# A mixture-of-experts layer whose routed rows carry their weight, and an attention in-projection that runs two steps ahead

### What does this kernel compute?

```python
x = x + attn_a0(layernorm(x))   # 16 heads of 8, scores times a decay, latent k and v
x = x + moe(layernorm(x))       # below
x = x + attn_b0(layernorm(x))   # 32 heads of 32
x = x + moe(layernorm(x))
x = x + attn_a1(layernorm(x))   # 16 heads of 8, scores plus a position bias
x = x + ffn(layernorm(x)); x = x + linear_attention(layernorm(x)); x = x + ffn(layernorm(x))

def moe(flat):                  # 4096 tokens, 7 routed experts, hidden size 512
    out = swiglu(flat, shared)
    top_vals, top_idx = top_k(softmax(flat @ router_w.T), 2)
    top_vals = top_vals / (top_vals.sum(-1, keepdims=True) + 1e-9)
    return out + sum over both choices of top_vals[k] * swiglu(flat, routed[top_idx[k]])
```

### Which lines change?

In the in-projection the turning of a batch runs one step, and q, k and v two steps, behind the normalising, which gets two buffers; the first batch is turned ahead of the fold; q waits for the q half of `lo` only. `hi` and `lo` now lie in `eT[0]` of attention, so the wait for the stores moves from the end of the phase into attention: to SP ahead of its loop and to ScalarE and VectorE at group 2. The stack loads are issued after batches 4 and 5.

In the mixture the share of a pair travels in column 129 of its row. `route` works the shares out right behind `both`; `c1` is written straight into `xs`, and GpSimd copies `c2` over it ahead of the second scatter. `low_x` copies the shares of a slot tile as well, and `take_out` scales four blocks of 128x128 by them instead of copying 128x512. A token's row number is now p * 32 + t instead of t * 128 + p, so that a partition's four rows of a batch are one run of 2 KB in `y_slots`. At the end TensorE adds the two rows of 512 tokens in PSUM (two 128x512 f32 matmuls by the identity a batch), VectorE adds the sum to x in one operation, and the loads form a ring of three.

The diff, cut to its core:

```diff
+        self.eT_even = sb("eT_even", [P, HG, TB, S])
+        self.hi = [self.eT_even[:, r, 0:2, :].bitcast(F32R) for r in range(2)]
+        self.lo = [self.eT_even[:, r, 2:4, :].bitcast(F32R) for r in range(2)]
+        self.stored = [sem(f"stored{r}") for r in range(2)]
...
-        xn = ph.sb("xn", [P, TB, DM])
+        xn = [ph.sb(f"xn{r}", [P, TB, DM]) for r in range(2)]
...
-        hi = [ph.sb(f"hi{r}", [P, 2, S], F32R) for r in range(2)]
-        lo = [ph.sb(f"lo{r}", [P, 2, S], F32R) for r in range(2)]
+        hi, lo, stored = ahead.hi, ahead.lo, ahead.stored
...
+                        if n in (4, 5):
+
+                            if n == 4:
                                 sp.wait_ge(ahead.zeroed, 4)
-                            sp.wait_ge(stored[n % 2], 16 * 4)
-                            ahead.load_stacks(sp, g, n % 2, n - 5, 0)
...
-                for r in range(2):
-                    sp.wait_ge(stored[r], 16 * 4 * B // 2)
...
+                        wait(dve, xp_ready, st.n(0) - 2)
+                        normalise(dve, g.x_all, g.mean_var, g.rstd, st.n(0), xn[st.slot(0, 2)], xn_done)
...
+                        if st.n(1) == 1:
+                            pe.wait_ge(w_loaded, 16 * n_loads)
+                            if latent:
+                                fold()
...
+                        x_q = x if latent else xT_rev[st.slot(2, 2)]
+                        wait(pe, lo_done, 2 * (n - 1) - 1)
+                        pe.matmul(bank_q, q_w, x_q[:], start=True, stop=True).then_inc(proj_done, 1)
                         wait(pe, lo_done, 2 * (n - 1))
+                        pe.matmul(bank_k, k_w, x[:], start=True, stop=True).then_inc(proj_done, 1)
...
+        eT = [ahead.eT_even, ph.sb("eT_odd", [P, HG, TB, S])]
...
+                for r in range(2):
+                    sp.wait_ge(ahead.stored[r], 16 * 4 * B // 2)
...
+                        if kb == 0 and j == 0 and n == 2:
+
+                            for ring in range(2):
+                                act.wait_ge(ahead.stored[ring], 16 * 4 * B // 2)
...
+        def pair(b, k=None):
+
+            both_rows = stage[:].rearrange("p a w -> p (a w)")[:, (b - 1) % Y_RING * 2 * S:((b - 1) % Y_RING + 1) * 2 * S]
+            return both_rows if k is None else both_rows[:, k * S:(k + 1) * S]
...
-                for b in range(B):
-
-                    wait(sp, added, TB * (b - 1))
+                for b in range(1, B + 1):
+
+                    wait(sp, summed, b - Y_RING)
                     for k in range(2):
-                        at = (k * B + b) * S
-                        sp.dma_start(stage[:, b % 2, k * S:(k + 1) * S].rearrange("p (t d) -> p t d", t=TB),
-                                     g.y_slots[at:at + S, :].rearrange("(t p) d -> p t d", p=P)
-                                     ).then_inc(y_loaded[b % 2], 16)
+                        rows = g.y_slots[k * B * S:(k + 1) * B * S, :].rearrange("(p t) d -> p t d", t=T)
+                        sp.dma_start(pair(b, k).rearrange("p (t d) -> p t d", t=TB), rows[:, (b - 1) * TB:b * TB, :]
+                                     ).then_inc(y_loaded[(b - 1) % Y_RING], 16)
...
+                pool.memset(xs[:, :, DM + 2:ROW], 0.0).then_inc(pool_set, 1)
+                pool.iota(xs[:, :, DM].bitcast(I32), pattern=[[1, T]], base=0, channel_multiplier=T
                           ).then_inc(ids_set, 1)
...
+                pool.wait_ge(c_done, 2)
...
+                    pool.tensor_copy(xs[:, half * HALF:(half + 1) * HALF, DM + 1], c2[:, half * HALF:(half + 1) * HALF]
+                                     ).then_inc(raised, 1)
+                    pool.wait_ge(raised, 2 * (half + 1))
...
+                pe.wait_ge(h_done, C * UNITS)
+                for b in range(1, B + 1):
+                    pe.wait_ge(y_loaded[(b - 1) % Y_RING], 32 * ((b - 1) // Y_RING + 1))
+
+                    wait(pe, added, b - 2)
+                    for k in range(2):
+                        ins = pe.matmul(g.ps[:, G_BANK + b % 2, :], g.ident[:], pair(b, k), start=(k == 0), stop=(k == 1))
+                    ins.then_inc(summed, 1)
...
+                    link(dve.tensor_tensor(sm[:], m1[:], m2[:], ALU.add))
+                    link(dve.tensor_scalar(sm[:], sm[:], 1e-9, None, ALU.add))
+                    link(dve.reciprocal(sm[:], sm[:]))
+                    for c, m in ((xs[:, :, DM + 1], m1), (c2[:], m2)):
+                        dve.tensor_tensor(c, m[:], sm[:], ALU.mult).then_inc(c_done, 1)
...
+                        dve.tensor_copy(share[:, i % 4, :], xg[i % 2][:, :, DM + 1]).then_inc(share_done, 1)
...
-                        dve.tensor_copy(y_tok[u % 2][:], y).then_inc(out_taken, 1)
+                        dve.wait_ge(share_done, slot_of(u) + 1)
+                        for s in range(TB):
+                            ins = dve.tensor_scalar(y_tok[u % 2][:, s, :], y[:, s, :],
+                                                    share[:, slot_of(u) % 4, s:s + 1], None, ALU.mult)
+                            ins.then_inc(out_taken if s == TB - 1 else y_scaled, 1)
...
-                        dve.wait_ge(y_loaded[(b - 1) % 2], 32 * ((b + 1) // 2))
+                        dve.wait_ge(summed, b)
                         dve.wait_ge(out_taken, b)
-                        for tb in range(TB):
-                            t = (b - 1) * TB + tb
-                            dve.scalar_tensor_tensor(g.x_all[:, t, :], stage[:, (b - 1) % 2, tb * DM:(tb + 1) * DM],
-                                                     c1[:, t:t + 1], g.x_all[:, t, :], ALU.mult, ALU.add
-                                                     ).then_inc(first_added, 1)
-                        dve.wait_ge(first_added, TB * b)
-                        for tb in range(TB):
-                            t = (b - 1) * TB + tb
-                            dve.scalar_tensor_tensor(g.x_all[:, t, :], stage[:, (b - 1) % 2, S + tb * DM:S + (tb + 1) * DM],
-                                                     c2[:, t:t + 1], g.x_all[:, t, :], ALU.mult, ALU.add
-                                                     ).then_inc(added, 1)
+                        x = batch_of(g.x_all, b)
+                        dve.tensor_tensor(x, g.ps[:, G_BANK + b % 2, :].rearrange("p (t d) -> p t d", t=TB), x, ALU.add
+                                          ).then_inc(added, 1)
                     if b >= 2:
-                        dve.wait_ge(added, TB * (b - 1))
+                        dve.wait_ge(added, b - 1)
```

More of the change, by code:

```diff
@@ L240, in project_small @@
         fold_ready, fold_done = ph.sem("fold_ready"), ph.sem("fold_done")
-        stored = [ph.sem(f"stored{r}") for r in range(2)]
         sp_settled = ph.sem("sp_settled")
@@ L266, in step @@
                 def step(st):
-                    if st.has(1):
-                        n, r = st.n(1), st.slot(1, 2)
+                    if st.has(2):
+                        n, r = st.n(2), st.slot(2, 2)
                         sp.wait_ge(lo_done, 2 * n)
@@ L316, in fold, with turned @@
                         act.activation(dst, src, ACT.Copy).then_inc(fold_done, 1)
[L318 to L333 removed]
+                def turned(st):
+                    act.wait_ge(xp_ready, st.n(1))
+                    wait(act, proj_done, 3 * (st.n(1) - 2))
+                    ins = act.activation(xT[st.slot(1, 2)][:], bank_x, ACT.Copy)
+                    if not latent:
+                        ins = act.activation(xT_rev[st.slot(1, 2)][:], bank_rev, ACT.Copy)
+                    ins.then_inc(xT_done, 1)
+                def step(st):
+                    if st.has(1):
+                        turned(st)
+                        if latent and st.n(1) == 1:
+                            fold()
+                    if st.has(2):
+                        n, r = st.n(2), st.slot(2, 2)
+                        wait(act, stored[r], 16 * 4 * (st.use(2, 2) - 1))
                         for k, bank in enumerate((bank_q, bank_k)):
@@ L409, in attend_small @@
         e = ph.sb("e", [P, HG, TB, S])
-        eT = [ph.sb(f"eT_{r}", [P, HG, TB, S]) for r in range(2)]
+        eT = [ahead.eT_even, ph.sb("eT_odd", [P, HG, TB, S])]
         o_sb = ph.sb("o_sb", [P, S])
@@ L639, in copies @@
                             wait(dve, pv_done, n - 2)
+                        if j == 0 and n == 2:
+                            for ring in range(2):
+                                dve.wait_ge(ahead.stored[ring], 16 * 4 * B // 2)
                         dve.tensor_copy(eT[r][:, j, kb, :], g.ps[:, TR_BANK + kb, :]).then_inc(tr_read[kb], 1)
@@ L1928, in dispatch_experts @@
     WIDE = [P, T, E]
+    Y_RING = 2 * W // (2 * S)
     with Phase(nc, name) as ph:
@@ L1944, in dispatch_experts @@
         idx = ph.sb("idx", [P, 4, TB], I32)
+        share = ph.sb("share", [P, 4, TB])
         ones, before = ph.sb("ones", [P, P]), ph.sb("before", [P, P])
@@ L1975, in dispatch_experts @@
```

(5 more changed lines are left out.)

59 lines of the change are left out of this document (17 added, 42 removed).

### What does the profiler show before the change?

One profiled execution on the slowest core, in us unless ns is written; L12 is line 12 of the kernel. 1 busy time (PEld: TensorE's weight loads), 2 busy tenths in 40 slices (PEclk: granted clock), 3 DMA queues, 4 the chain that ended last, 5 costly groups with the idle time before them and its releaser, 6 DMA issues. The chain is left out here.

```text
span 4114.7 us, 57764 instructions
## 1 busy us (share of the span) xinstructions
PE 3392.2 (82%) x18344; PEld 2100.2 (51%) x18344; DVE 3022.4 (73%) x7017; ACT 2469.5 (60%) x4537; POOL 1173.2 (29%) x920
## 2 busy tenths in 40 slices
PE   4888888687955999999999995799279999857875
PEld 2555555465742555555554543577156666533433
DVE  4999999665874777777777763488458888658985
ACT  1888888534732655656555652477069999743324
POOL 1000000034421565665666663634100000000111
PEclk8999999978976999999999996899589999978877
DMA  3222221112426666667666640233232222200000
GB/s 118 51 49 47 50 41 24 29 49 99 141 96 93 85 89 83 92 84 90 84 88 84 88 63 9 77 129 122 81 93 47 33 41 46 37 27 1 0 1 27
DMA packets 215537, 265.93 MB, mean 65 GB/s; under 512 B 95632, under 2 KB 119505, under 8 KB 215110
## 3 DMA queue, kind: packets, MB, share of 16 engines
q1 hardware_dynamic: 205510, 241.25, 33.2%
q0 software_dynamic: 9728, 20.99, 1.5%
HBM read 103.36 MB, written 57.08 MB: 39 GB/s over the span
## 5 line engine op out<-in xcount | busy, mean ns | idle before, releaser
L1141 DVE TENSOR_REDUCE at_b_top<-ps 128x1 f32<-128x512 f32 x1024 | 661.6, 680 | 355.3 <-PE ps L901 354.2
L1030 ACT ACTIVATE at_b_e<-ps 128x512 f32<-128x512 f32 x1024 | 582.8, 598 | 475.3 <-PE ps L907 462.3
L573 ACT ACTIVATE at_a_e<-at_a_logits,at_a_neg_top 128x512 f32<-128x512 f32 x1024 | 656.0, 715 | 123.3 <-DVE at_a_neg_top L633 122.0
L800 POOL TENSOR_TENSOR at_b_e_pair<-at_b_e 128x1024 f32<-128x1024 f32 x256 | 603.5, 2377 | 402.7 <-PE ps L929 400.3
L497 PE MATMUL ps<-at_a_in_k,at_a_in_q 96*128 96x512 f32 x1024 | 477.0, 492 | 149.3 <-DVE at_a_clipped L601 117.6
L901 PE MATMUL ps<-at_b_k,at_b_q 96*128 96x512 f32 x1024 | 500.2, 492 | 41.8 <-DMA at_b_k<-at_b_k_hi 39.7
L566 ACT ACTIVATE at_a_eT<-ps 128x512 f32<-128x512 f32 x896 | 461.0, 588 | 0.7 <-PE ps L510 0.4
L907 PE MATMUL ps<-at_b_q,at_b_k 98*128 98x512 f32 x1024 | 427.1, 418 | 19.0 <-ACT at_b_e L1030 18.6
L629 DVE CUSTOM_DVE_ANT_0 at_a_logits<-ps,at_a_in_strip 128x512 f32<-128x512 f32 x512 | 340.5, 688 | 87.6 <-PE ps L497 35.6
L497 PEld LDWEIGHTS ps<-at_a_in_k,at_a_in_q 96*128 96x128 f32 x1024 | 185.4, 191 | 360.8 <-DVE at_a_clipped L601 207.7
L601 DVE TENSOR_SCALAR at_a_clipped<-ps 128x512 f32<-128x512 f32 x512 | 351.3, 686 | 24.0 <-PE ps L497 22.9
(11 more groups left out here) (330 smaller groups left out, 6230.6 us busy)
## 6 DMA issues: line engine op xcount, KB each, us to landing
moe_stage<-in_moe_w SPq DMA_DIRECT2D x46, 768.0 KB, 4.2
at_b_q<-at_b_q_hi SPq DMA_DIRECT2D x128, 256.0 KB, 5.7
at_b_k<-at_b_k_hi SPq DMA_DIRECT2D x128, 256.0 KB, 7.5
at_b_q<-at_b_q_lo SPq DMA_DIRECT2D x64, 256.0 KB, 7.6
at_b_k<-at_b_k_lo SPq DMA_DIRECT2D x64, 256.0 KB, 8.0
slot_rows<-empty_slots SPq DMA_DIRECT2D x44, 288.0 KB, 4.8
moe_xg<-slot_rows SPq DMA_DIRECT2D x44, 288.0 KB, 4.5
at_a_in_q<-q_hi SPq DMA_DIRECT2D x128, 64.0 KB
```

Of the source, the lines that this page charges most:

```text
L573: act.activation(e[:, j, qb, :], logits[:, j % 2, qb, :], ACT.Exp, bias=neg_top[:, j % 2, qb:qb + 1]).then_inc(exp_done, 1)
L800: pool.tensor_tensor(e_pair[:, j, :, :], e[r][:, j, 0:2, :], e[r][:, j, 2:4, :], ALU.add).then_inc(pair_done, 1)
L1030: act.activation(e[r][:, j, b, :], g.ps[:, ST_BANK + b % 2, :], ACT.Exp).then_inc(exp_done, 1)
L1141: dve.tensor_reduce(top[:, t, j, qb:qb + 1], g.ps[:, bank, :], AX_X, ALU.max).then_inc(max_done, 1)
```

### How long did it take before?

| | us |
|---|---|
| median of 3 runs (4114.18 to 4117.96) | 4114.37 |
| the traced execution, its own time | 4116.48 |
| its span | 4114.7 |
| in-projections | about 24 to 92 and 2965 to 3033 |
| mixtures | about 824 to 1226 and 2523 to 2926 |

### What did the forecast say?

The in-projection was taken as a latency loop, not an engine at its limit; projections -27.0, routing -2.1, slot units +5.6 and tails -13 sum to -36.5, taking 4116.5 traced to 4080, median 4078 us; range 4060 to 4098.

### What happened to the run time?

New time over old: 0.9895, so faster.

The changed kernel takes 4072.67 us (median of 4 runs, 4068.93 to 4075.66); the kernel before, run beside it, 4115.25 (4114.18 to 4117.96). The ratio is 0.9895, with a 95% interval of 0.9878 to 0.9912: 42.6 us less. The forecast was 4078, from a sum of -36.5. The traced execution took 4068.93 us, its span is 4067.1, 47.6 less than before. It is the shortest of the four, so a few us of this difference are scatter between executions. One f32 matmul stands as two records in the profile (x2), so the tail's 16 matmuls are 32.

The account below looks back on a forecast made before the run.

Parts of the forecast that it names:

- likeliest case: Whole kernel: the forecast itself, 4078 us, own range 4068 to 4088, chance 0.43.
- In-projection, the loop: Both in-projections: idle before the transposes goes, batch 4's stores come 10.7 us earlier in the first, 8.1 in the second.
- The hold: In-projections, batches 7 and 8: copies wait for stores slowed by stack loads, eating about 10 us of each projection's gain.
- Rival A: In-projections: no hold, a batch takes 3.3 and 4.2 us to the end; 4058 us, chance 0.20.
- The barrier: In-projection's end: store landings not waited for; attention 28.5 us after batch 4's stores, before 32.6; 4.1 gained each.
- Rival C: In-projections: the loop's gain is lost, only the barrier's 6.8 us go; 4091 us, chance 0.12.
- Routing: Mixture's routing: the five share operations hide in VectorE's wait for the counting matmuls, -1.0 us each, -2.1 in all.
- Slot units: Mixture's 22 slot units: four scalings replace one copy, 0.14 us a unit on the chain, +5.6 us in all.
- Rivals D and E: Slot units: D, no scaling hidden, 4090 us, chance 0.12; E, a PSUM scaling costs 0.68, 4144, chance 0.03.
- Tail: Mixture's end: TensorE adds the pairs, 3.6 us at the slow clock, then 0.86 a matmul; -6.5 us each, -13 in all.
- Rival B: Mixture's tail: TensorE stays at the lower clock, or slow pairs make it fall back; 4100 us, chance 0.10.

Follow-up runs that it names:

- ring of four: Changed kernel with four places instead of two for hi and lo, stack loads still behind batches 4 and 5: 4052.63 us, kernel before 4112.67.
- one store a batch: Changed kernel with four places for hi and lo, VectorE adding the tail's pairs, and one 1 MB DMA a batch for four: 4042.54 us.
- shares at the end: Changed kernel with the five small operations for the shares moved back to the end of routing: 4075.97 us, kernel before 4111.85.
- plain take-out: Changed kernel with a slot unit's output copied by one 128x512 operation, unscaled, instead of four scalings: 4069.62 us, kernel before 4114.70.

### Why was the prediction right?

It was right in the total, 4078 for 4072.67, inside even the likeliest case's own 4068 to 4088, and every mechanism of the forecast is in the trace. Sizes were off: in the traced pair the projections gave 5 us more than forecast, the slot units cost 1.5 less and the shared units gave 1 that wasn't in the sum, while the tails gave 2.8 less. That part of the misses cancelled is luck.

- *In-projection, the loop*: the stores of batch 4 were put near 49 and 2992.5 in the old trace's time. They went at 47.48, and in the second 26.0 us after the phase's first load, for 27.6 by my figure. The step mis-sized is "TensorE could run a batch every 3.27 us ... 4.16 us": it adds the last matmul's whole length, but matmuls overlap, and start to start a batch took 3.05 and 3.94. For VectorE I had taken paces, for TensorE a length. Over three batches this is 0.7 of the 1.5 and 1.6 us. The other 0.9 lie ahead of batch 1's stores, which went at 38.34 for 39.2, and in the second projection 14.2 us after the first load for 15.1: in the first, the k matmul that I had priced at 1.71 took 0.99 to the next start. That the matmul ahead of it ran at the lower clock level is read from its pace, 1.71 us again; the granted clock of the profile is 1.00 from 34 to 36.
- *The hold*: forecast from the trace of before at about 10 us a projection. Present: 7.5 + 7.2 and 4.1 + 7.2 us of waiting; taken away by the ring of four it gave 7.6 and 8.4, and with one store a batch attention started 12.6 and 10.6 us earlier than in the changed kernel. Rival A (no hold, 4058) fell with these waits, and the ring of four shows that its time was within reach in another way.
- *The barrier*: "28.5 us after batch 4's stores may go" was 27.9 and 27.3, counted from the issue. The 4.1 us that I put to this were not all the barrier's: put back, it costs 2.6 and 2.3.
- *Rival C* (the loop gains nothing) fell: batch 4's stores alone came 12.4 us earlier.
- *Routing*: -1.0 and -1.2 for -1.0 each; shown by the shares at the end.
- *Slot units*: 0.14 us a unit was 0.10 over 21 units (0.09 by the plain take-out), +4.1 for +5.6. The mechanism is as forecast, a pace of 0.26 and 1.03 us up to `h` for 0.93. By the Trainium skill (VectorE: DVE Perf Modes, "The TRN2 errata") four such operations from PSUM cost 1.03 as an estimate and one 0.66; the first agrees with the row, the second is above the pace of 0.61 here, and the measured 0.10 a unit lies between the 0.05 worked out from the page and my 0.14. Rivals D and E fell: the slack was there, and a scaling from PSUM takes 0.26.
- *Tail*: the largest miss, -10.2 for -13. The slow start was taken as 3.6 us; it is 5.7 in the first mixture, which costs 1 us more, and some 4 in the second. The allowance of 0.9 us for waits for pairs was too small: even with the clock up throughout, the time from the first pair to the last addition was 15.8 us, for 8 x 1.71 = 13.7 at TensorE's pace of 0.86 a matmul. My 0.45 us of later loads didn't appear (8.95 us from the last take-out to the first load, 9.04 before). Rival B fell: the clock was at 1.00 from 1192 on.
- What I had not costed: 0.5 us less in each mixture between `x_lo` and the first take-out. Plain take-out shows it too; its cause was not looked for.
- Executions of one and the same phase differ: from attention's first matmul to the first mixture's `x_lo` the fourteen traces have 767 to 773 us, with no pattern by edit that I can read. One part can be told: from the normalising to `x_lo` a mixture with the shares moved takes 38.2 us, but 35.1 in three of them, the ring of four's first among these. TensorE, busy without a gap in both, had a granted clock of 0.83 there from 805 to 810 us; in the changed kernel it was 0.50 in the stretch that answers to it, 812 to 817. This is why the totals can't decide between terms of 2 us and the stretches can.

### What carries over to other kernels?

When a loop is sped up, look first at what its outputs wait for: a ring that was just wide enough at the old pace was the bound here at once, and two more places, in a buffer that was there anyway, gave 17 us. Price an engine's work by starts, not by lengths, on TensorE too. And split an edit into what prepares the data and what uses it: the weights in the rows made the tail short, while handing the sum to TensorE, idle until then and at a granted clock of 0.50, gave some of it back.

### What did the runs show of the hardware?

- Issuing a DMA takes SP 0.30 to 0.46 us in most cases, single stores took up to 2.37 us (ring of four) with others still under way. With four stores of 256 KB a batch made into one of 1 MB, attention began 5.6 us earlier at the same number of bytes.
- TensorE, after 12.71 us without work, stayed at the 1.2 GHz level for some 5.7 us of full work and cost the tail 2.2 (some 4 us and 1.5 in the second mixture); kept busy by matmuls that nobody reads, it had the upper level from the first pair.
- Work didn't always raise the clock: at the first mixture's start TensorE was busy for all of 812 to 829 us in the changed kernel, with transposes and the router's matmuls, at a granted clock of 0.50.
- Twelve loads of 64 KB into 8 partitions among full-width stores held a ring of two by 7.5 and 7.2 us; issued behind the stores, the longest such wait was 1.95 us, and with four places there was none.
- Scaling 128x128 f32 from PSUM by a number per partition goes at a pace of 0.26 us, the same as from SBUF.
